# Attention scores from float32r parts in PE row tiles of two heads, a layout by selection matmuls, and masks moved to TensorE and GpSimd

### What does this kernel compute?

```python
# x: (4, 1024, 256); 16 heads of 16 dimensions; every sublayer is x = x + layernorm(sublayer(...))
q, k, v = split(layernorm(x) @ w_qkv.T + b_qkv)               # layer 0; layer 1 takes x itself through its projection
scores0 = einsum('bhqd,bhkd->bhqk', q, k) / sqrt(16) + causal
scores1 = where(causal, einsum('bqhd,bkhd->bhqk', q, k) / 16 + slopes * (k_pos - q_pos), lowest)
attn = softmax(scores)                                        # fp32
out = einsum('bhqk,bhkd->bqhd', attn, v) @ w_out + b_out
# between the two attentions: a mixture of 16 experts, 4 of them chosen for each of 256 tokens; after them: a linear layer
```

### Which lines change?

q and k are split into two float32r parts. Three products (high with high, high with low, low with high) fill 48 rows, and two rows take minus the maximum. Two heads stand in partitions 0 to 63 and 64 to 127, so that a matmul of one half and one of the other stand beside each other in two row tiles. The layout is made by matmuls with 0/1 (and scale) matrices that GpSimd builds, evicted by ScalarE and VectorE; no part goes through DRAM. For half of layer 1 that work stands beside the experts. The positions of layer 1 are added by a matmul too.

The mask of the maxima is added on TensorE (two bf16 matmuls for each of the two halves), and VectorE reduces two or four heads in one operation of up to 1,024 columns. The mask of the transposed scores is a product of integers (the bits of the probability times 0 or 1) on GpSimd, behind exp. Both passes take their PSUM from three slots of two banks; before, each pass had three banks. The issue of the maxima's DMA moves from ScalarE to the SyncE queue. The early maxima of layer 1 are gone: its attention begins when its whole projection has been evicted. In the experts the products have two buffers instead of three.

```diff
@@ attend: tensor
             if s[0] == "M":
-                _, hs, j, k0, keys = maximum_units(layer, qc)[s[2]]
...
-                for i, h in enumerate(hs):
-                    last = nc.tensor.matmul(bank[:, i * keys:(i + 1) * keys], qT[0:rows, g, qc, h, j * P:(j + 1) * P],
-                                            kT[0:rows, g, k0 // C, h, k0 % C:k0 % C + keys], start=True, stop=True,
-                                            skip_group_check=True)
+                masked, a0, per, j, k0, keys = maximum_units(layer, qc)[s[2]]
+                wait_for_slot(pe, s)
+                for a in range(a0, a0 + per):
+                    places = [psum[:, slot_bank(s) + half, (a - a0) * keys:(a - a0 + 1) * keys] for half in range(2)]
+                    for half in range(2):
+                        last = nc.tensor.matmul(places[half], qT[halves[half], g, qc, a, j * P:(j + 1) * P].bitcast(F32R),
+                                                kT[halves[half], g, a, k0:k0 + keys].bitcast(F32R),
+                                                start=True, stop=not masked, skip_group_check=True)
+                    for part in range(2 * masked):
+                        for half in range(2):
+                            last = nc.tensor.matmul(places[half][:, keys - masked_keys(layer):], t["eyes"][halves[half], part],
+                                                    t["later_keys"][layer][halves[half], part],
+                                                    start=False, stop=part == 1, skip_group_check=True)
...
@@ attend: gpsimd, behind exp
+    def mask(pool, b):
+
+        k, n = b
+        v, (_, q0, q1, diagonal) = block_no[b], blocks_of(layer, tasks[k][1])[n]
+        block = prob[:, v % PROBS].rearrange("p a h q -> p (a h) q")[:, :, 0:diagonal].bitcast(I32)
+        seen = t["seen"][:, 0:diagonal].rearrange("p (h q) -> p h q", h=1).to_broadcast([P, GH, diagonal])
+        pool.wait_ge(scores_free, unit_end[b])
+        nc.gpsimd.tensor_tensor(block, block, seen, ALU.mult).then_inc(prob_masked, 1)
...
@@ project_qkv: the parts
-        for dst in (qk32[:, i % 4, 0:width(m)], parts[:, i, 0, 0:width(m)]):
-            nc.scalar.activation(dst, psum[:, qk_at[i], 0:width(m)], ACT.Identity, bias=t["b_qk"][:, layer, m:m + 1],
-                                 scale=scale if m < 2 else 1.0).then_inc(qk_left, 1)
+        nc.scalar.activation(parts[:, i % 3, 0, here].bitcast(F32R), psum[:, product_bank(i), here], ACT.Identity,
+                             bias=t["b_qk"][:, layer, m:m + 1]).then_inc(rounded, 1)
...
+        nc.vector.scalar_tensor_tensor(parts[:, i % 3, 1, here].bitcast(F32R), psum[:, product_bank(i), here],
+                                       t["b_qk"][:, layer, m:m + 1], parts[:, i % 3, 0, here], ALU.add, ALU.subtract)\
+            .then_inc(low_done, 1)
...
@@ project_qkv: the layout
-    def store(engine, i):
...
-    def load(engine, i, g):
...
+    def select(pe, i, a):
...
+        for part, kind in enumerate((K_HIGH, K_LOW) if m >= 2 else (Q_HIGH, Q_LOW)):
+            for half in range(2):
+                last = nc.tensor.matmul(psum[:, bank + half, here],
+                                        t["select"][halves[half], a, kind].rearrange("p h b d -> p (h b d)").bitcast(F32R),
+                                        parts[halves[half], i % 3, part, here].bitcast(F32R),
+                                        start=part == 0, stop=part == 1 and layer == 0, skip_group_check=True)
...
+        last.then_inc(selected, 1)
```

More of the change, by code:

```diff
@@ L19 @@
 BF16 = mybir.dt.bfloat16
+F32R = mybir.dt.float32r
 I32 = mybir.dt.int32
@@ L128, in maximum_units, with masked_keys, retired_by @@
             keys = min(C, end - k0)
-            per = min(GH, C // keys)
-            per = {3: 2}.get(per, per)
-            units += [(k0 + keys == end, list(range(h, h + per)), j, k0, keys) for h in range(0, GH, per)]
+            per = pairs_together(keys)
+            units += [(k0 + keys == end, a, per, j, k0, keys) for a in range(0, PAIRS, per)]
     return units
 def unmasked_tiles(layer, qc):
[L137 to L146, removed]
+    return sorted({j for masked, _, _, j, _, _ in maximum_units(layer, qc) if not masked})
+def masked_keys(layer):
+    return P * (1 + layer)
+def retired_by(layer, i):
+    return ({0: 2, 1: 2} if layer == 0 else {1: 2, 2: 2, 0: 1}).get(i)
 def plan(layer):
@@ L190, in plan, with take @@
                 sums.append((("O", k), 2))
-    second = delayed + values + [o for o, _ in sums] + [("O", len(tasks) - 1)]
+    second = delayed + values + [o for o, _ in sums] + [("P", len(tasks) - 1, 0)] * layer + [("O", len(tasks) - 1)]
     pe = act = dve = 0.0
[L194 to L197, removed]
+    free, users = [0.0] * SLOTS, [None] * SLOTS
+    rows, ready, prob_free, block_no = {}, {}, [0.0] * PROBS, {}
+    out, slot_of, before = [], {}, {}
+    def take(s):
+        slot = min(range(SLOTS), key=lambda each: free[each])
+        slot_of[s], before[s], users[slot] = slot, users[slot], s
+        return slot
     while first or second:
@@ L466, in project_qkv @@
     ln = Normalise(nc, sem, t, AT_QKV, f"p{layer}")
[L467 to L482, removed]
+    (norm_done, transposed, normT_done, qk_made, rounded, low_done, selected, first_left, second_left, v_made, v_left) = (
+        sem(n + name) for name in ("norm_done", "transposed", "normT_done", "qk_made", "rounded", "low_done", "selected",
+                                   "first_left", "second_left", "v_made", "v_left"))
@@ L635, in normalise @@
+            return slice(u * C, (u + 1) * C)
+        return slice(u * q_columns, (u + 1) * q_columns) if layer else slice(0, C)
     def normalise(dve, root_no, tiles):
@@ L860, in tensor @@
-        if layer:
-            t["early_scores1"](pe, 0, slice(EARLY_UNITS, None))
-    return Project(Stage(sync, scalar, vector, gpsimd, tensor), ln, normalise, transpose, copy, product, leave, split,
-                   make_values, take_values, clear_maxima, beside)
-def attend(nc, sem, layer, t, out):
-    qT, kT, val, psum = t["qT"], t["kT"], t["val"], t["psum"]
-    scores, ring, accs = psum[:, 0:DEPTH, :], psum[:, DEPTH:2 * DEPTH, :], psum[:, 6:8, :]
-    tasks, steps = tasks_of(layer), plan(layer)
-    early = [early_steps(layer, k) for k in range(len(tasks))]
-    rows, rows_max = score_rows(layer)
+            if layer == 0 and i == 1:
+                transpose(pe, 1)
@@ new lines, in tensor @@
+            if i % HALF:
+                for a in range(PAIRS):
+                    select(pe, i - 1, a)
+            if i % HALF == HALF - 1:
+                make_values(pe, i // HALF)
+                for a in range(PAIRS):
+                    select(pe, i, a)
+    return Project(Stage(sync, scalar, vector, gpsimd, tensor), ln, normalise, transpose, copy, product, round_high, lower, select,
+                   (leave_first, leave_second), make_values, take_values)
+def attend(nc, sem, layer, t, out):
+    qT, kT, val, psum = t["qT"][layer], t["kT"], t["val"], t["psum"]
+    accs = psum[:, 6:8, :]
+    tasks = tasks_of(layer)
+    steps, slot_of, before = plan(layer)
@@ L887, in attend @@
     unit_end = {}
-    begun = early[0][:EARLY_UNITS] + early[1] + early[0][EARLY_UNITS:]
-    for s in begun + steps:
-        qc = tasks[s[1]][1]
+    for s in steps:
         if s[0] in "MT":
@@ L904, in attend @@
             blocks=block_end[len(tasks) - 1])
-    def maxima(k):
-        return tops[:, k, 0]
     def sync(sp):
@@ new lines, in tensor @@
+                wait_for_slot(pe, s)
+                for a in range(a0, a0 + per):
+                    places = [psum[:, slot_bank(s) + half, (a - a0) * (q1 - q0):(a - a0 + 1) * (q1 - q0)] for half in range(2)]
+                    for half in range(2):
+                        last = nc.tensor.matmul(places[half], kT[halves[half], g, a, kb * P:(kb + 1) * P].bitcast(F32R),
+                                                qT[halves[half], g, qc, a, q0 - qc * C:q1 - qc * C].bitcast(F32R),
+                                                start=True, stop=True, skip_group_check=True)
@@ L1027, in vector, with link @@
     def vector(dve):
-        maxima_of(dve, steps)
-    def maxima_of(dve, some):
-        for s in some:
+        def link(ins):
+            dve.wait_ge(t["vector_linked"], linked(t, ins))
+        offset = OFFSET / SCALE[layer]
+        for s in steps:
             k = s[1]
@@ new lines, in gpsimd, with heads_to_rows @@
+    def gpsimd(pool):
+        for s in steps:
+            if s[0] == "E" and s[1:3] in masked_no and unit_no[s] + 1 == unit_end[s[1:3]]:
+                mask(pool, s[1:3])
+            if s[0] == "O" and layer == 0:
+                heads_to_rows(pool, s[1])
+    def heads_to_rows(pool, k):
+        g, qc = tasks[k]
+        if k == len(tasks) - 1:
+            for i in range(2):
+                out.root(pool, i)
+                t["head_root"](pool) if i == 0 else None
+        pool.wait_ge(heads_left, k + 1)
```

(7 more changed lines are left out.)

660 lines of the change are left out of this document (322 added, 338 removed).

### What does the profiler show before the change?

The page is one execution under the profiler, slowest core; times in us unless marked ns, Lnnn a source line. Parts: engine busy times, 40 slices in busy tenths (PEclk is TensorE's granted clock), DMA queues, the critical chain, the costliest instruction groups (busy, mean ns, idle before and its releaser), DMA issues.

```text
span 439.6 us, 5977 instructions; the slowest of 8 cores (419.4 to 439.6 us)
## 1 busy us (share of the span) xinstructions
PE 362.0 (82%) x2073; PEld 183.6 (42%) x2073; DVE 271.9 (62%) x821; ACT 164.7 (37%) x328; POOL 103.5 (24%) x177
## 2 busy tenths in 40 slices
PE   0599689559889999989989999998775899899742
PEld 0455134214322423323457677776431343434431
DVE  1666997547887978820533375336879889931463
ACT  1143134224526465658631011312211456676121
POOL 1421323287207010231221911001010400000063
PEclk9988658756857888889999999999985799999967
DMA  6135875945000023010059242120452720000001
GB/s 184 52 88 163 137 155 149 167 137 67 15 1 19 1 69 115 10 54 15 2 162 256 79 143 73 25 56 16 121 140 87 159 45 1 1 3 2 0 1 48
DMA packets 29786, 33.20 MB, mean 76 GB/s; under 512 B 9755, under 2 KB 22747, under 8 KB 29740
## 3 DMA queue, kind: packets, MB, share of 16 engines
q1 hardware_dynamic: 21719, 25.18, 22.6%
q0 software_dynamic: 7424, 7.49, 8.3%
q10 hardware_dynamic: 612, 0.15, 0.2%
HBM read 23.53 MB, written 4.78 MB: 64 GB/s over the span
## 4 chain that ended last, share of the span: by engine, by line
PE 60%; DVE 18%; DMA 10%; issue 4%; POOL 4%; ACT 3%; SPq 0%; POOLq 0%; DVEq 0%
PE psum L982 12%; PE psum L968 11%; PE psum L949 10%; PE psum L1410 7%; DVE psum L1042 6%; PE psum L823 6%; DMA qT<-topT 5%; PE psum L1428 4%; PE psum L1215 3%; ACT prob L1013 2%; PE psum L971 2%; DMA x<-in_x 2%; PE psum L837 2%; DVE tops L1046 2%; POOL rstd L423 2%
## 5 line engine op out<-in xcount | busy, mean ns | idle before, releaser
L1013 ACT ACTIVATE prob<-psum 128x512 f32<-128x512 f32 (+3 forms) x240 | 119.8, 560 | 119.5 <-PE psum L971 89.7
L949 PE MATMUL psum<-kT,qT 96*128 96x512 bf16 (+5 forms) x288 | 94.5, 396 | 17.4 <-DVE tops L1042 10.2
L1042 DVE CUSTOM_DVE_ANT_0 psum<-psum,mask_row 128x256 f32<-128x256 f32 (+3 forms) x192 | 93.0, 542 | 24.9 <-PE psum L949 24.1
L968 PE MATMUL psum<-qT,kT 99*128 99x512 bf16 (+11 forms) x320 | 92.0, 351 | 11.6 <-DMA qT<-topT 9.1
L1046 DVE TENSOR_REDUCE tops<-psum 128x1 f32<-128x512 f32 x96 | 61.6, 682 | 13.2 <-PE psum L949 12.4
L982 PE MATMUL psum<-prob,val 128*32 128x512 f32 (+7 forms) x640 | 69.5, 513 | 0.0
L949 PEld LDWEIGHTS psum<-kT,qT 96*128 96x128 bf16 (+1 forms) x288 | 26.3, 107 | 79.9 <-DVE tops L1042 37.5
L968 PEld LDWEIGHTS psum<-qT,kT 99*128 99x128 bf16 (+1 forms) x320 | 32.9, 105 | 52.0 <-ACT prob L1013 26.0
L971 PE MATMUL psum<-unseen,ident_b 128*128 128x128 bf16 (+1 forms) x256 | 48.2, 221 | 0.0
L422 POOL TENSOR_SCALAR shifted<-moments 128x1 f32<-128x1 f32 (+2 forms) x23 | 5.3, 232 | 137.6 <-DVE moments L409 137.0
L1085 POOL DMA_DIRECT2D norm<-qk x32 | 15.8, 499 | 80.3 <-ACT qk L1023 80.3
(11 more groups left out here) (107 smaller groups left out, 386.2 us busy)
## 6 DMA issues: line engine op xcount, KB each, us to landing
prob<-in_w_in SPq DMA_DIRECT2D x14, 256.0 KB, 2.7
prob<-in_w_down SPq DMA_DIRECT2D x14, 128.0 KB, 2.8
k_parts<-scratch POOLq DMA_DIRECT2D x9, 192.0 KB, 7.7
kT<-k_parts POOLq DMA_DIRECT2D x9, 192.0 KB, 5.2
w_qkv<-in_w_qkv SPq DMA_DIRECT2D x2, 768.0 KB, 11.0
kT<-scratch SPq DMA_DIRECT2D x24, 64.0 KB, 2.8
w_qkv<-in_w_in SPq DMA_DIRECT2D x6, 256.0 KB, 4.4
q_parts<-scratch SPq DMA_DIRECT2D x6, 192.0 KB, 7.9
```

Of the source, the lines that this page charges most:

```text
L949: last = nc.tensor.matmul(bank[:, i * keys:(i + 1) * keys], qT[0:rows, g, qc, h, j * P:(j + 1) * P], kT[0:rows, g, k0 // C, h, k0 % C:k0 % ...
L968: last = nc.tensor.matmul(to, kT[0:rows_max, g, kb // CT, h, kb % CT * P:(kb % CT + 1) * P], qT[0:rows_max, g, qc, h, q0 - qc * C:q1 - qc ...
L1013: nc.scalar.activation(prob[:, v % PROBS, h0:h0 + count, 0:q1 - q0], scores[:, e % DEPTH, 0:count * (q1 - q0)].rearrange("p (h q) -> p h q ...
L1042: last = nc.vector.tensor_tensor_reduce(cols, cols, t["mask_row"][:, layer, C - keys:C], 1.0, 2 * MASKED, ALU.add, ALU.max, accum_out=tops ...
```

### What were the times without the change?

| | before |
|---|---|
| median of the timed runs | 449.77 us (449.26 to 450.28, 2 runs) |
| the profiled execution | 441.44 us |
| its span, slowest core (7) | 439.6 us (all cores: 419.4 to 439.6) |
| PE busy | 362.0 us, 82% |
| VectorE busy | 271.9 us, 62% |
| ScalarE busy | 164.7 us, 37% |
| GpSimd busy | 103.5 us, 24% |
| mean granted clock of core 7 | 0.862 |

### Faster or slower?

Slower: a run takes 8.3% more time than it did.

The changed kernel takes 487.27 us (median of 11 runs, 485.84 to 488.18) against 449.77 us: 8.3% slower, ratio 1.083 (1.080 to 1.085). In the series of the experiments the kernel before had medians of 443.2 to 444.6 us, so that the distance to it is 37 to 44 us. The profiled execution took 486.7 us, with a span of 484.9 us on the slowest core.

A forecast was written before the change was run, and what follows sets the result against it. TensorE was taken to set the pace, VectorE close behind and binding after the change. Terms of 54 us less and 21 more gave 33 less; the forecast took 36 less, 414 us, range 388 to 442.

The forecast's parts named there:

- about 120 us less work: TensorE in both attentions: halved passes and a moved mask, less new masks, take off about 120 us, more than the path returns.
- the masks on GpSimd, priced at 2 us: Between exp and the values: GpSimd's masks share the engine with other chains and add about 2 us.
- the clock that TensorE might lose: TensorE as it idles: some clock lost, taken to be within the range, with no size of its own.
- 48.2 us of matmuls: Mask of the transposed scores on TensorE, over both layers: its 48.2 us mostly go.
- 93 us less by halving: The two score passes on TensorE: float32r at about bf16 cost, two halves running together, so 93 us less.
- 20 us of new masks: TensorE: the new masks of the maxima give some 20 us back.
- strongest rival of the prediction: Score passes: float32r takes two or more times bf16's time, concurrency gives nothing back; about 465 us; chance of slower 0.11.
- 135 to 140 us of reductions: Maxima on VectorE: 181 us become 135 to 140; the 40 to 45 us saved lie on the path.
- The layout without DRAM: Layout ahead of the attention: leaving DRAM gives another 12 us, as the 13.2 us wait for the maxima's rows goes.
- The experts: 5 us expected: Experts' stage: the selections and their wide evictions burden it by about 5 us.
- The early maxima: 3 us expected: Layer 1's attention: losing its early maxima adds about 3 us.
- PSUM slots shared by both passes: 6 us expected: Both attentions: three slots shared by both passes starve VectorE and ScalarE at times, adding about 6 us.

### Why was the prediction wrong?

Forecast were 414 us and a faster kernel, because TensorE and VectorE, which pace both attentions, would both lose work. The kernel takes 487.3 us, 8% more than the 449.8 us before. The step that failed is the one on TensorE: about 120 us less work was forecast, and it was busy for 368.6 us where it had been busy for 362.0. Beside it the masks on GpSimd, priced at 2 us, cost 34, and the clock that TensorE might lose was left to the range without a price.

**The main cause: TensorE was no less busy, and it waited more.** On the slowest core its idle time rose from 77.6 to 116.3 us, 38.7 of the 45.3 us by which the span grew, and its busy time by 6.6. Of the idle time 30.5 us are waits ahead of the values until GpSimd had masked. With that mask put back on TensorE, its idle time was 76.2 us, as before the change, but it was busy for 411.0 and the kernel took 484.3 us. So what the change took from TensorE was made up by new work and a lower clock, and the mask that it moved away came back as waits.

The 120 us were added up from groups that overlap. The two passes and the mask stood on the page with 94.5, 92.0 and 48.2 us, 234.7 together; with each overlap counted once they kept TensorE busy for 160.0 us, and the passes with the new masks do so for 132.2 in the changed kernel, 28 less. Against that stand 19.8 us of selections and 5.3 of positions. That this is work and not the clock alone shows where the clocks are alike: the kernel before on core 5, with a mean granted clock of 0.89, and the changed kernel with that mask back on TensorE and a better order of the two passes, with 0.90 on its slowest core (469.3 us), each over its whole span:

```profile
0.00:438.00 438.00, 353.84 (x2073) 181.16 (x2073) 271.41 (x821) 164.26 (x328) 103.40 (x177) 0.89 0.32 76
```

```profile
0.00:469.00 469.00, 389.81 (x2629) 213.88 (x2629) 250.02 (x431) 164.13 (x218) 78.34 (x150) 0.90 0.14 38
```

TensorE, the first of the busy times, has 389.8 us for 353.8: with the mask in the same place in both, the rest of the change gave it 36 us more.

The clock fell as well. Its mean was 0.893 to 0.909 on cores 0 to 5 of the kernel before and 0.837 to 0.865 on all eight after; over 85 us in the middle of layer 0 it was 0.90 to 0.98 and 0.64 to 0.79. The prediction read TensorE's pace from 4 us in which the engine was busy throughout at 0.81; in these 4 us cores 6 and 7 alone had 0.81, and five of the other six had 1.00.

**The order of the two passes costs 15 us, most likely through the clock.** In the same 85 us VectorE waited 34.0 us for TensorE (12.5 before) and TensorE was idle 21 us (5 before). With the mask of the transposed scores left out on every engine the kernel took 452.9 us; with that mask on TensorE it took 484.3, and then 452.3 with the maxima over every second key (one run) and 484.5 with exp over half the columns (one run). Work taken from TensorE in the score pass or from VectorE in the maxima gives some 30 us, work taken from ScalarE none; and leaving out the masks of layer 0's maxima, which TensorE adds while VectorE has the longer work, gave 4.5. So I read it that VectorE paces the stretches of maxima and TensorE those of scores.

With the same work in another order, the maxima issued further ahead, the kernel took 469.3 instead of 484.3 us, so 15 us are the order alone, and there TensorE's idle time did not fall (78.4 for 76.2 us) but its busy time did (389.8 for 411.0). In the old order the stretches in which VectorE works alone leave TensorE little to do (1.42 of 4 us), the next windows have a clock of 0.50, 1.2 GHz, and there TensorE is the slow one; in the 85 us the better order had 0.92 to 0.98 on all cores, 2.4 GHz nearly throughout, against 0.72 to 0.88. The Trainium skill, TensorE: Matmul & The Clock Gate, in "HAM oscillation — how this bites in real kernels", describes a loop whose waits let the clock fall so that each next burst starts at half rate; there the wait is one for a DMA, here the trace has the same pattern with VectorE as what is waited for.

**GpSimd's masks were priced at 2 us and cost 34.** Against the kernel with this mask nowhere (452.9 us) they cost 34 us. That they stand between exp and the values was seen; that GpSimd works through its queue in order was not followed up. The masks stand behind chains that before had nobody waiting: behind the division of the first half of the queries TensorE stood idle 18.7 us, and with that division left out the kernel took 473.1 us, 14.1 less. They also stand ahead of a layernorm's root that the experts need: on the slowest cores it began 3.1 us behind the attention's last copy of sums, where it had begun 5.2 us ahead of it. One mask of 512 columns took 1.27 us, 64 of them 63.9 us. The Trainium skill, GPSIMD Engine Reference, "3.1 Elementwise — side-by-side cycle accounting", gives about 2.6 cycles for each element of an operation on two tensors, measured with an add, and its "1. Specifications" a clock of 1.2 GHz; an estimate from that page is 1.1 us for 512, and the trace has 1.27 for the integer product.

**Taking that mask from TensorE was worth what GpSimd then cost.** The prediction counted 48.2 us of matmuls as mostly gone, and the matmuls went. With this part alone undone the kernel took 484.3 us, with the mask nowhere 452.9: 31 us saved on TensorE, 34 spent through GpSimd, and the 3 us between them are within the scatter of the runs. The places differ: as means over the cores GpSimd's masks cost 23.6 us in layer 0, 5.2 in the experts and 3.1 in the attention of layer 1, TensorE's 15.7 in layer 0 and 12.4 in layer 1. A mask on TensorE in layer 0 and on GpSimd in layer 1 was not run.

**TensorE's saving in the passes was mis-sized.** Forecast were 93 us less by halving, and 20 us of new masks. By the same groups, overlaps and all, it was 186.5 to 133.9 us, 53 less, and 37.0 us of masks for the maxima. The data type is not the reason. At full clock a float32r pair of 512 columns in two row tiles starts 0.23 us ahead of the next one, and 0.34 us where it stands behind values (start us, us, engine, line; changed kernel):

```profile
163.70 0.50 PE L991 MATMUL psum<-qT,kT 64*128 64x512 f32 x2
...
164.04 0.40 PE L967 MATMUL psum<-kT,qT 64*128 64x512 f32 x2
...
164.27 0.40 PE L991 MATMUL psum<-qT,kT 64*128 64x512 f32 x2
```

One bf16 matmul of as many columns, for one head, took the same 0.22 to 0.23 us before (core 0, at full clock):

```profile
131.62 0.39 PE L949 MATMUL psum<-kT,qT 96*128 96x512 bf16 x1
131.85 0.38 PE L968 MATMUL psum<-qT,kT 99*128 99x512 bf16 x1
132.07 0.38 PE L949 MATMUL psum<-kT,qT 96*128 96x512 bf16 x1
```

So the strongest rival of the prediction, that float32r would take two or more times a bf16 matmul's time, is refuted; the time came out on its side for another reason. The clock is not the whole reason for the long passes: in the better order, at a mean clock of 0.900, they took 136.6 us. How much goes to the weights (0.19 us a load at full clock, up to 0.34 at half; 0.11 for a bf16 load before) was not tried. The maxima's masks are not the answer either: without them in layer 0 the kernel gained 4.5 us.

**VectorE's saving was mis-sized too, and was lost again.** Forecast were 135 to 140 us of reductions instead of 181; measured are 133.5. But the 181 count an overlap twice: the maxima had taken 157.8 us, so that 24 us came off and not 40 to 45. The forecast that this saving lies on the path failed as well: the idle time of VectorE ahead of the same reductions grew from 38.1 to 62.0 us, by as much as they had become shorter.

**The layout without DRAM: 12 us expected, about 10 found on the slowest core, 1 as a mean.** The 13.2 us wait is gone; on the other cores of the kernel before it had been 6.2 to 12.7 us. The second task of layer 0 ended at 91 to 93 us on all cores of the changed kernel, and at 86 to 101 us before. Against it stands what the layout now costs TensorE.

**The experts: 5 us expected, 21.7 measured.** Some 5 to 7 of them come with GpSimd's masks: with the mask back on TensorE this stage was 7.4 us shorter as a mean, with it nowhere 5.2; I put that down to the late root. The rest is the projection of layer 1 beside the experts, where TensorE has no gap (kernel before, then changed kernel; us, busy of PE, PEld, DVE, ACT, POOL, clock):

```profile
245.00:300.00 55.00, 55.00 (x244) 42.37 (x244) 26.07 (x73) 8.88 (x20) 10.87 (x9) 1.00 0.24 66
```

```profile
252.00:343.00 91.00, 89.97 (x402) 65.67 (x401) 37.76 (x94) 15.19 (x31) 8.41 (x13) 0.96 0.28 81
```

Its groups in the second stretch, of 17.3 us together with the smaller forms, against 3.7 us of products there before:

```profile
L811 PE MATMUL psum<-normT,w_qkv 128*128 128x512 f32 x8 | 3.8, 592 | 0.0
L856 PE MATMUL psum<-w_qkv,normT 128*128 128x256 f32 x16 | 3.7, 386 | 0.0
L828 PE MATMUL psum<-parts,select 64*128 64x512 f32 x16 | 2.9, 440 | 0.2 <-ACT kT L633 0.2
```

With this work moved behind the experts their stage was 15.3 us shorter as a mean, the next 17.7 longer, and the kernel took 488.3 us: it is paid in full in either place. Before, much of the layout was DMA, which took no TensorE time.

**The early maxima: 3 us expected, none found.** The kernel before without them took 442.2 against 444.6 us (ratio 0.997, 0.991 to 1.002).

**PSUM slots shared by both passes: 6 us expected.** For ScalarE they were not scarce, since half the exp gave nothing. Whether the maxima would gain from more slots was not tried; the order in which TensorE fills them cost 15 us.

What stays open: with the mask of the transposed scores on TensorE as before and the better order, the kernel still took 469.3 us against 444.6. In the profiled executions, as means over the cores, the distance is 33 us: 16 in layer 0's attention, 16 in the experts, 6 in the attention of layer 1, and 4 less in the rest. For the experts it is the TensorE work that replaced DMA. What the 16 of layer 0 consist of beyond the maxima's masks was not separated, nor was the price of the clock alone, and the changed kernel with GpSimd's masks and the better order together was not run. The prices also do not add up: 31 us for TensorE's mask, 32 us for half the maxima and 15 us for the order were each taken alone, and they share the same time.

### What carries over to other kernels?

Take an engine's saving from its whole busy time, not from a sum of groups that overlap, and set the new work against it. Where two engines work in one pipeline, less work for each is a gain only if the issue order keeps both supplied; before counting a saving, look whether a stretch remains in which one of them works alone, and what clock TensorE has behind it. Read that clock on every core, as one core can differ. An engine at 24% busy is no free place for an operation in the middle of a chain: read what stands ahead of it in that engine's queue, above all anything that waits for a DMA. And work put beside a stage costs its full time if that stage's busiest engine, at full clock, is the one that gets it.

### What did the runs show of the hardware that was not expected?

- TensorE's granted clock followed the order of the same instructions: over 85 us it was 0.72 to 0.88 on the eight cores in one order, 0.92 to 0.98 in the other, and on the slowest cores 486 against 620 matmuls fell into 72 busy us.
- 256 bf16 matmuls of 128 columns in pairs of row tiles (21.7 busy us) gave back 4.5 us when left out, while 256 with full rows for the mask of the transposed scores (128 of them of 64 columns) gave back 31 us for 34.9 busy us. Busy time did not foretell the price; I put it down to the place in the chain.
- An integer product of 512 columns on GpSimd took 1.27 us, as much as its float product of 512 columns (1.26 us).
- Two float32r matmuls of 64 rows and 512 columns side by side in two row tiles started 0.23 us ahead of the next pair at full clock, as one bf16 matmul of 96 rows and 512 columns did; their weight loads took 0.19 us for 0.11.
